# AdaLN transformer block on eight cores: the first group of V summed once for each half of the tokens, and its two banks evicted and waited for apart

## The chip, the cores and the metric

The kernel runs on the 8 cores of one Trainium2 chip, as one launch. The metric is the device time of the slowest core in microseconds (us). The input has four batches of 256 tokens; two cores share a batch. Each core computes the output of its own 128 tokens, and for that the keys and values of all 256 tokens of its batch. The cores don't exchange anything.

## What is computed

For each batch `x` [256, 512] and a conditioning vector `c` [512]:

```python
mod = (silu(c) @ wmod).reshape(6, 512)            # sa, ca, ga, sb, cb, gb
ga, gb = sign(ga) * max(|ga|, 0.25), sign(gb) * max(|gb|, 0.25)
h = layernorm(x) * (1 + ca) + sa
q, k, v = h @ Wq + bq, h @ Wk + bk, h @ Wv + bv   # 512 -> 4096
q, k = rms_norm(q) * gq, rms_norm(k) * gk         # over all 4096 features
attn = softmax(q_head @ k_head.T / sqrt(128))     # 32 heads of 128
x = x + ga * ((attn @ v) @ Wo + bo)
h = layernorm(x) * (1 + cb) + sb
x = x + gb * (h @ W.T + bias + low_rank(h))
```

All of it is float32.

## The kernel before

**Stages.** Up to about 93 us of the span the core forms `h`, and streams Wq and Wk in pairs of heads: queries in plain float32 (line 752), keys from weights that are split into a high and a low part, with three products each (line 757: high by high, high by low, low by high, in the float32r type). From there on come V and attention. This case is about the joint between the two.

**V.** V of 256 tokens by 4096 features is computed in 8 groups of 512 features (`NG = 8`), one group for four heads. Each group is a sum over 4 chunks of the model dimension (`KT = 4`), so that there are 32 chunks c, with group c // 4 and k = c % 4. ScalarE rounds a chunk of Wv to its high part (`hi_wv`, line 345), VectorE forms the low part (`lo_wv`, line 534), and `values(c)` on TensorE (lines 811 to 822) multiplies: for each half t of the tokens (128 each) three products of 512 columns, into the PSUM bank `v_bank[t]`, which is bank 6 for t = 0 and bank 7 for t = 1. When a group's four chunks are in, ScalarE copies bank 6 (`copy_v`, line 380, counted by the semaphore `v_copied`) and VectorE bank 7 (`copy_v`, line 599, counted by `v_copied_dve`). There is one pair of banks, so the first chunk of the next group waits for both copies (lines 816 and 817).

**Norms.** The squares of q and k are summed over partitions by products of one column (`sum_squares`, line 892). VectorE makes from them the reciprocal roots, and TensorE spreads those of the keys over all partitions through diagonal matrices (line 913, counted by `rk_mm`). ScalarE copies the result (`rk`, line 401), and each head's scores are multiplied by it.

**Attention of head n** is a relay of the engines: TensorE scores (line 828), VectorE `maxima` (line 585: scaling and row maximum, then line 588: the negated maximum), ScalarE `exp` (line 385, followed by a read of the row sum), VectorE `normalise` (lines 593 and 595), TensorE transposes (line 839), ScalarE `copy_pT` (line 391), TensorE `weigh` (line 849), ScalarE `copy_o` (line 397), TensorE `project` with Wo (line 857).

**What sets the order.** Every engine's program is written out by hand, and each engine runs its own in order, stopping at semaphore waits. TensorE at the joint: `values(0)`, scores of heads 0 and 1, the sums of squares, `values(1)`, `values(2)`, the diagonals, `values(3)`, `values(4)` (the first chunk of the second group), scores of head 2, `values(5)`, transposes of head 0; then one round for each head n, with the transposes of head n+1, scores of n+3, `values(n + 6)`, weigh n and project n-1. ScalarE: `hi_wv(5)`, `hi_wv(6)`, the copy of `rk`, `copy_v(0)`, `exp(0)`, `exp(1)`, `copy_pT(0)`, `exp(2)`, `hi_wv(7)`. VectorE: `maxima(0)`, `maxima(1)`, `normalise(0)`, `copy_v(0)`, `normalise(1)`, `maxima(2)`, `lo_wv(6)`, `normalise(2)`. SyncE issues all loads of weights from one queue: it sends the load of chunk c of Wv (c from 8 on) when `wv_lo` has reached c - 7, and those of Wo and of the late modulation weights as their slots are given back. GpSimd only sets constants at the start.

After attention, 5 warming products (line 939) bridge a wait of TensorE, and the second layer norm and the feed-forward part follow.

Of the kernel before, what the change touches and what calls it, by code (L numbers as in the profile page):

```python
# [11 lines left out]
B, S, D = 4, 256, 512  # L12
H, HD = 32, 128
INNER = H * HD
P = 128
KT = D // P
# [19 lines left out]
WV_SLOTS = 8  # L36
# [28 lines left out]
def after(eng, sem, n):  # L65
    if n > 0:
        eng.wait_ge(sem, n)


def adaln_block(nc, x, c_col, wmod_early, wmod_late, wk, wq, wv, wo, vecs, rows, w_ffn, lora_a_t, lora_b_t, lora_w, out):  # L70
    ctx = ExitStack()
    with ctx:
        def sb(name, shape, dt=F32):
            return ctx.enter_context(nc.sbuf_tensor(name, shape, dt))

        def sem(name):
            return ctx.enter_context(nc.semaphore(name))
# [9 lines left out]
        hcat = sb("hcat", [P, KT, 2 * S], F32R)  # L87
# [35 lines left out]
        hi_chunk = w_hi[:, :].rearrange(chunk, s=WV_SLOTS)  # L123
        lo_chunk = w_lo[:, :].rearrange(chunk, s=WV_SLOTS)
# [25 lines left out]
        s_bank, t_bank, o_bank, sum_bank, v_bank = bank[0:2], bank[2:4], bank[4], bank[5], bank[6:8]  # L150
# [20 lines left out]
        w_hi_done, w_lo_done = sem("w_hi_done"), sem("w_lo_done")  # L171
        k_mm, k_ready, k_squared, k_summed = sem("k_mm"), sem("k_ready"), sem("k_squared"), sem("k_summed")
        q_mm, q_squared, q_ready, q_summed = sem("q_mm"), sem("q_squared"), sem("q_ready"), sem("q_summed")
        rms_mm, rms_var, rms_root, rms_ready = sem("rms_mm"), sem("rms_var"), sem("rms_root"), sem("rms_ready")
        diag_ready, rk_mm, rk_ready = sem("diag_ready"), sem("rk_mm"), sem("rk_ready")
        wv_hi, wv_lo, v_mm, v_copied, v_copied_dve = (
            sem("wv_hi"), sem("wv_lo"), sem("v_mm"), sem("v_copied"), sem("v_copied_dve"))
# [15 lines left out]
        def k_place(n):  # L193

            j = n % 2
            return k_bank[j if n < 2 else (n // 2 + 1) % BANKS][:, j * S:(j + 1) * S]
# [99 lines left out]
        def _(act):  # L296
# [79 lines left out]
            hi_wv(6)  # L376

            def copy_v(g):
                act.wait_ge(v_mm, KT * (g + 1))
                nc.scalar.activation(v[:, g, 0], v_bank[0][:, :], ACT.Copy).then_inc(v_copied, 1)  # L380

            def exp(n):
                act.wait_ge(negmax_done, n + 1)
                after(act, t_mm, n - PROBS + 1)
                nc.scalar.activation(prob[n % PROBS], scaled[n % 2], ACT.Exp, scale=rms[:, 4, 0:1], bias=negmax[:, n % 2:n % 2 + 1],  # L385
                                     accum_out=rowsum[:, n % 2:n % 2 + 1]).then_inc(exp_done, 1)
# [7 lines left out]
            def copy_o(n):  # L394
# [2 lines left out]
                nc.scalar.activation(oT[:, n % 2], o_place(n), ACT.Identity,  # L397
                                     bias=vec[:, VEC_BV, n:n + 1]).then_inc(o_ready, 1)

            act.wait_ge(rk_mm, 1)  # L400
            nc.scalar.activation(rk[:, :], rk_bank[:, 0:S], ACT.Copy).then_inc(rk_ready, 1)
            copy_v(0)
            exp(0)
            exp(1)
            copy_pT(0)
# [2 lines left out]
            for n in range(H):  # L408
                if n + 1 < H:
                    copy_pT(n + 1)  # L410
                if n + WV_SLOTS < CHUNKS:
                    hi_wv(n + WV_SLOTS)
                if n + AHEAD < H:
                    exp(n + AHEAD)
                if (n + LEAD) % KT == KT - 1 and n + LEAD < CHUNKS:
                    copy_v((n + LEAD) // KT)
                copy_o(n)
# [18 lines left out]
        def _(dve):  # L436
# [21 lines left out]
            for t in range(TT):  # L458
                dve.wait_ge(x_in[t], 16)
                last = nc.vector.bn_stats(stats[:, t, :], x_sb[:, t, :])  # L460
            link(last)
            for t in range(TT):
                last = nc.vector.bn_aggr(mv[:, t, :], stats[:, t, :])
# [117 lines left out]
            def maxima(n):  # L581
                i = n % 2
                dve.wait_ge(s_mm, n + 1)
                after(dve, exp_done, n - 1)
                nc.vector.tensor_tensor_reduce(scaled[i], s_bank[i][:, 0:S], rk[:, :], 1.0, LOWEST, ALU.mult, ALU.max,  # L585
                                               rowmax[:, i:i + 1]).then_inc(max_done, 1)
                dve.wait_ge(max_done, n + 1)
                nc.vector.tensor_tensor(negmax[:, i:i + 1], rowmax[:, i:i + 1], rms[:, 4, 1:2], ALU.mult).then_inc(negmax_done, 1)  # L588

            def normalise(n):  # L590
                i = n % 2
                dve.wait_ge(exp_done, n + 1)
                nc.vector.reciprocal(rowinv[:, i:i + 1], rowsum[:, i:i + 1]).then_inc(inv_done, 1)
                dve.wait_ge(inv_done, n + 1)
                nc.vector.tensor_scalar(prob[n % PROBS], prob[n % PROBS], rowinv[:, i:i + 1], None, ALU.mult).then_inc(prob_ready, 1)

            def copy_v(g):
                dve.wait_ge(v_mm, KT * (g + 1))
                nc.vector.tensor_copy(v[:, g, 1], v_bank[1][:, :]).then_inc(v_copied_dve, 1)  # L599
# [65 lines left out]

            maxima(0)
            maxima(1)
            normalise(0)
            copy_v(0)
            normalise(1)  # L670
            maxima(2)
            lo_wv(6)
# [39 lines left out]
            for j in range(2):  # L712
                dve.wait_ge(x1_mm, j + 1)
                last = nc.vector.bn_stats(stats[:, j, :], x1_bank[j][:, 0:D // 2])
# [16 lines left out]
            for j, cols in enumerate(HALF):  # L731
                last = nc.vector.tensor_tensor(gb_bias[:, cols], x1_bank[j][:, 0:D // 2], gb_bias[:, cols], ALU.add)
# [6 lines left out]
        def _(pe):  # L739
            mm = nc.tensor.matmul  # L740
# [10 lines left out]
            def queries(n, k):  # L751
                return mm(q_place(n), raw_pair[:, SLOT["q", n // 2], n % 2, k, :], h[:, k, 0:OWN], start=k == 0, stop=k == KT - 1)  # L752
# [14 lines left out]
            for k in range(KT):  # L767
                for t in range(TT):
                    last = nc.tensor.transpose(xT_bank[k // 2][:, (k % 2) * S + t * P:(k % 2) * S + (t + 1) * P],
                                               xn[:, t, k * P:(k + 1) * P], ident[:])  # L770
# [4 lines left out]
            for k in range(KT):  # L775
                pe.wait_ge(h_ready, k + 1)
                for n in range(2):
                    last = queries(n, k)
            last.then_inc(q_mm, 1)
            for n in range(2):  # L780
                pe.wait_ge(head_in[0][n], 16)
                for k in range(KT):
                    last = mm(k_place(n), first_k[:, n, k, :], h[:, k, :], start=k == 0, stop=k == KT - 1)
            last.then_inc(k_mm, 1)

            def query_pair(p):
                pe.wait_ge(raw_in[SLOT["q", p]], LANDED["q", p])
                after(pe, q_ready, max(2 * (p - BANKS) + 2, 2) if p >= BANKS - 1 else 0)
                for n in (2 * p, 2 * p + 1):
                    for k in range(KT):  # L790
                        last = queries(n, k)
                last.then_inc(q_mm, 1)
# [15 lines left out]
            key_pair(PAIRS - 1)  # L808
            query_pair(PAIRS - 1)

            def values(c):

                g, k, s = c // KT, c % KT, c % WV_SLOTS
                pe.wait_ge(wv_lo, c + 1)
                if k == 0:
                    after(pe, v_copied, g)
                    after(pe, v_copied_dve, g)
                for t in range(TT):
                    tok, low = slice(t * P, (t + 1) * P), slice(S + t * P, S + (t + 1) * P)
                    for i, (lhs, rhs) in enumerate(((tok, hi_chunk), (low, hi_chunk), (tok, lo_chunk))):  # L820
                        last = mm(v_bank[t][:, :], hcat[:, k, lhs], rhs[:, s], start=k == 0 and i == 0, stop=k == KT - 1 and i == 2)  # L821
                last.then_inc(v_mm, 1)

            def scores(n):
# [68 lines left out]
                return last  # L893

            pe.wait_ge(q_ready, H - 2)
            values(0)
            pe.wait_ge(k_ready, H)
            scores(0)
            scores(1)
# [3 lines left out]
            for t in range(TT):  # L903
# [2 lines left out]
            pe.wait_ge(q_squared, H)  # L906
            sum_squares(TT, [acc_q[:, j * OWN:(j + 1) * OWN] for j in range(2)]
                        + [last_q[:, j * OWN:(j + 1) * OWN] for j in range(HPG)]).then_inc(rms_mm, 1)
            values(1)
            values(2)  # L910
            for t in range(TT):
                pe.wait_ge(diag_ready, t + 1)
                last = mm(rk_bank[:, t * P:(t + 1) * P], ones[:], diag[:, t], start=True, stop=True)
            last.then_inc(rk_mm, 1)
            values(3)
            values(4)
            scores(2)
            values(5)
# [31 lines left out]
            for k in range(KT):  # L950
# [4 lines left out]
                last = mm(rank_bank[:, 0:OWN], lora_a[:, k], h2T[:, k], start=k == 0, stop=k == KT - 1)  # L955
# [63 lines left out]
```

## Time and profile before

| | us |
|---|---|
| median of 3 runs | 228.03 (227.53 to 249.14) |
| the profiled execution, slowest core | 227.54 |
| its span, first to last instruction, core 0 | 225.8 |
| spans of the eight cores | 223.4 to 225.8 |
| TensorE busy, core 0 | 216.2 |
| VectorE busy | 146.4 |
| ScalarE busy | 110.8 |

Time stamps count from the start of a core's own span. In a row of the timeline stand the start, the duration of all instructions that the row merges, the engine, the line, the operation with its output and inputs, and how many there are (x2); in brackets stands the idle time before it and what ended it. PE is TensorE's products, PEld its weight loads, DVE is VectorE, ACT is ScalarE, SPq the queue of SyncE. Products are pipelined: one of 512 columns is shown as 0.39 us long while the next one starts 0.23 us after it. PEclk is the granted clock of TensorE as a share of 2.4 GHz.

### The profile page before, as it was taken

The page shows a single profiled execution, that of the slowest core. Times are in us where ns is not written, and L with a number is a line of the kernel's source. Part 1 is how long each engine was busy: PE and PEld are TensorE (multiplying, and loading weights), DVE is VectorE, ACT ScalarE, POOL GpSimd, SP SyncE. Part 2 cuts the span into 40 slices and gives each one's busy share as a digit, 9 for nine tenths or more (in the row PEclk, how much of TensorE's full clock was granted, in tenths as well). Part 3 has the DMA queues.
Part 4 walks back from the last instruction along what each step waited for, and adds up shares of the span by engine and source line. Part 5 has one row for each costly group of instructions (what it writes and reads, how often), then busy time and mean ns, then how long its engine had stood idle before and what let it go on. Part 6 is the DMA issues. An engine that isn't in the chain of part 4 may idle for free.

```text
span 225.8 us, 3998 instructions; the slowest of 8 cores (223.4 to 225.8 us)
## 1 busy us (share of the span) xinstructions
PE 216.2 (96%) x1366; PEld 185.5 (82%) x1366; DVE 146.4 (65%) x384; ACT 110.8 (49%) x253; POOL 0.9 (0%) x8
## 2 busy tenths in 40 slices
PE   7999899999999999995999999999999999989985
PEld 7999899999999999984877776776777777766865
DVE  1325866787695879744476757865868877665561
ACT  5022545545453355443485655755557665435520
POOL 1000000000000000000000000000000000000000
PEclk9999999999999999979999999999999999999999
DMA  5989878998996991194114599977755913314101
GB/s 94 329 293 293 303 237 265 321 265 253 332 282 200 283 339 34 25 288 154 46 44 148 154 204 356 291 211 238 226 185 142 303 68 96 91 49 101 41 0 46
DMA packets 17011, 43.07 MB, mean 191 GB/s; under 512 B 2144, under 2 KB 2656, under 8 KB 16352
## 3 DMA queue, kind: packets, MB, share of 16 engines
q1 hardware_dynamic: 16704, 42.30, 62.5%
q10 hardware_dynamic: 288, 0.52, 0.9%
q8 instruction: 11, 0.18, 0.4%
q14 instruction: 8, 0.07, 0.1%
HBM read 42.55 MB, written 0.26 MB: 190 GB/s over the span
## 4 chain that ended last, share of the span: by engine, by line
PE 83%; DMA 6%; DVE 3%; SPq 3%; ACT 1%; issue 1%; ACTq 0%; DVEq 0%
PE bank L821 20%; PE bank L757 19%; PE bank L752 11%; PE bank L857 10%; DMA lora_col<-lora_w 6%; PE bank L828 6%; PE bank L849 6%; PE bank L839 3%; PE bank L948 2%; PE bank L892 1%; SPq L226 1%; PE bank L864 1%; SPq L210 1%; PE bank L873 1%; PE bank L881 1%
## 5 line engine op out<-in xcount | busy, mean ns | idle before, releaser
L821 PE MATMUL bank<-w_hi,hcat 128*128 128x512 f32 x128 | 46.4, 444 | 2.5 <-DVE v L599 2.5
L757 PE MATMUL bank<-hcat,w_hi 128*128 128x256 f32 x240 | 44.8, 287 | 0.9 <-DVE w_lo L492 0.9
L757 PEld LDWEIGHTS bank<-hcat,w_hi 128*128 128x128 f32 x240 | 37.2, 191 | 1.1 <-issue 1.1
L757 PE MATMUL bank<-hcat,w_lo 128*128 128x256 f32 x120 | 33.9, 283 | 0.0
L752 PE MATMUL bank<-h,w_raw 128*128 128x128 f32 x256 | 31.2, 275 | 0.0
L821 PEld LDWEIGHTS bank<-w_hi,hcat 128*128 128x128 f32 x128 | 24.4, 194 | 7.6 <-issue 2.9
L752 PEld LDWEIGHTS bank<-h,w_raw 128*128 128x128 f32 x256 | 30.1, 192 | 0.1
L857 PE MATMUL bank<-wo_raw,oT 128*128 128x512 f32 x58 | 29.7, 594 | 0.0
L585 DVE CUSTOM_DVE_ANT_0 work<-bank,rk 128x256 f32<-128x256 f32 x32 | 13.6, 424 | 21.0 <-PE bank L828 18.3
L821 PE MATMUL bank<-w_lo,hcat 128*128 128x512 f32 x64 | 25.7, 402 | 0.0
L391 ACT ACTIVATE work<-bank 128x256 f32<-128x256 f32 x32 | 12.3, 383 | 27.2 <-PE bank L839 27.2
L385 ACT ACTIVATE work<-work,negmax,rms 128x256 f32<-128x256 f32 x32 | 19.2, 600 | 8.9 <-DVE negmax L588 8.7
L757 PEld LDWEIGHTS bank<-hcat,w_lo 128*128 128x128 f32 x120 | 22.9, 191 | 0.0
L839 PEld LDWEIGHTS bank<-ident,work 128*128 128x128 f32 x64 | 8.7, 142 | 16.8 <-issue 11.5
L309 ACT ACTIVATE w_hi<-w_raw 128x1024 fp32r<-128x1024 f32 x14 | 14.8, 1058 | 15.1 <-issue 15.1
L534 DVE TENSOR_TENSOR w_lo<-wv_raw,w_hi 128x512 fp32r<-128x512 f32 x32 | 21.8, 685 | 0.4 <-ACT w_hi L345 0.4
L849 PEld LDWEIGHTS bank<-work,v 128*128 128x128 f32 x128 | 19.0, 190 | 2.9 <-issue 0.6
L487 DVE TENSOR_TENSOR w_lo<-w_raw,w_hi 128x1024 fp32r<-128x1024 f32 x14 | 17.1, 1223 | 4.7 <-ACT w_hi L309 4.7
L849 PE MATMUL bank<-work,v 128*128 128x128 f32 x128 | 19.5, 275 | 0.2 <-ACT oT L397 0.2
L345 ACT ACTIVATE w_hi<-wv_raw 128x512 fp32r<-128x512 f32 x32 | 19.5, 623 | 0.0
L828 PE MATMUL bank<-kT,qT 128*128 128x256 f32 x64 | 18.9, 380 | 0.0
L336 ACT ACTIVATE work<-kT 128x512 f32<-128x512 f32 x15 | 9.4, 626 | 16.0 <-DVE kT L510 16.0
(132 smaller groups left out, 274.6 us busy)
## 6 DMA issues: line engine op xcount, KB each, us to landing
w_raw<-wq SPq DMA_DIRECT2D x16, 512.0 KB, 6.0
wv_raw<-wv SPq DMA_DIRECT2D x32, 256.0 KB, 6.6
wo_raw<-wo SPq DMA_DIRECT2D x32, 256.0 KB, 4.0
w_raw<-wk SPq DMA_DIRECT2D x14, 512.0 KB, 6.6
w_raw<-wmod_late SPq DMA_DIRECT2D x4, 1024.0 KB, 7.8
wv_raw<-wmod_early SPq DMA_DIRECT2D x4, 512.0 KB, 8.8
w_raw<-wk SPq DMA_DIRECT2D x4, 256.0 KB, 13.3
w_raw<-w_ffn SPq DMA_DIRECT2D x1, 1024.0 KB, 10.0
```

The source lines that it names most:

```text
L309: nc.scalar.activation(hi_pair[:, p % SPLIT], raw_pair[:, SLOT["k", p]], ACT.Copy).then_inc(w_hi_done, 2)
L345: nc.scalar.activation(hi_chunk[:, c % WV_SLOTS], raw_chunk[:, c % WV_SLOTS], ACT.Copy).then_inc(wv_hi, 1)
L385: nc.scalar.activation(prob[n % PROBS], scaled[n % 2], ACT.Exp, scale=rms[:, 4, 0:1], bias=negmax[:, n % 2:n % 2 + 1], accum_out=rowsum[:, ...
L487: nc.vector.tensor_tensor(lo_pair[:, p % SPLIT], raw_pair[:, SLOT["k", p]], hi_pair[:, p % SPLIT].bitcast(F32), ALU.subtract).then_inc(w_l ...
L534: nc.vector.tensor_tensor(lo_chunk[:, s], raw_chunk[:, s], hi_chunk[:, s].bitcast(F32), ALU.subtract).then_inc(wv_lo, 1)
L752: return mm(q_place(n), raw_pair[:, SLOT["q", n // 2], n % 2, k, :], h[:, k, 0:OWN], start=k == 0, stop=k == KT - 1)
L757: last = mm(k_place(n), lhs[:, s, n % 2, k, :], hcat[:, k, rhs], start=k == 0 and i == 0, stop=k == KT - 1 and i == 2)
L821: last = mm(v_bank[t][:, :], hcat[:, k, lhs], rhs[:, s], start=k == 0 and i == 0, stop=k == KT - 1 and i == 2)
L828: mm(s_bank[n % 2][:, 0:S], qT[:, n], kT[:, n], start=True, stop=True).then_inc(s_mm, 1)
L839: last = nc.tensor.transpose(t_bank[n % 2][:, k * P:(k + 1) * P], prob[n % PROBS][:, k * P:(k + 1) * P], ident[:])
L849: last = mm(o_place(n), v[:, n // HPG, k, n % HPG * HD:(n % HPG + 1) * HD], pT[n % 2][:, k, :], start=k == 0, stop=k == TT - 1)
L857: mm(sum_bank[:, :], oT[:, n % 2], wo_raw[:, n % WO_RAW], start=n == 0, stop=n == GATED_WO - 1).then_inc(wo_mm, 1)
```

## The change

TensorE no longer walks the first group chunk by chunk with both halves of the tokens. A new `first_values(t, k)` does the three products of one half and one chunk. The places stay the same and each holds as many products as before: where `values(0)` stood, stand half 0 of chunks 0 and 1; where `values(1)` and `values(2)` stood, half 0 of chunks 2 and 3 and half 1 of chunks 0 and 1; where `values(3)` stood, half 1 of chunks 2 and 3. The last product of half 0 counts up a new semaphore `v_first`; the products of half 1 count up `v_mm` as whole chunks did. ScalarE's copy of the first group's bank 6 waits for `v_first` in place of `v_mm`, and stands ahead of the copy of `rk`. VectorE's copy of bank 7 goes ahead of `normalise(0)`. In all later groups the first chunk waits for bank 6's copy ahead of its half 0, and for bank 7's copy ahead of its half 1.

```diff
+        v_first = sem("v_first")
@@ scalar
             def copy_v(g):
-                act.wait_ge(v_mm, KT * (g + 1))
+                if g:
+                    act.wait_ge(v_mm, KT * (g + 1))
+                else:
+                    act.wait_ge(v_first, 1)
                 nc.scalar.activation(v[:, g, 0], v_bank[0][:, :], ACT.Copy).then_inc(v_copied, 1)
@@
+            copy_v(0)
             act.wait_ge(rk_mm, 1)
             nc.scalar.activation(rk[:, :], rk_bank[:, 0:S], ACT.Copy).then_inc(rk_ready, 1)
-            copy_v(0)
             exp(0)
@@ vector
             maxima(0)
             maxima(1)
+            copy_v(0)
             normalise(0)
-            copy_v(0)
             normalise(1)
@@ tensor
+            def value_products(c, t):
+                k, s = c % KT, c % WV_SLOTS
+                tok, low = slice(t * P, (t + 1) * P), slice(S + t * P, S + (t + 1) * P)
+                for i, (lhs, rhs) in enumerate(((tok, hi_chunk), (low, hi_chunk), (tok, lo_chunk))):
+                    last = mm(v_bank[t][:, :], hcat[:, k, lhs], rhs[:, s], start=k == 0 and i == 0, stop=k == KT - 1 and i == 2)
+                return last
+
+            def first_values(t, k):
+
+                pe.wait_ge(wv_lo, k + 1)
+                last = value_products(k, t)
+                if t:
+                    last.then_inc(v_mm, 1)
+                elif k == KT - 1:
+                    last.then_inc(v_first, 1)
+
             def values(c):
 
-                g, k, s = c // KT, c % KT, c % WV_SLOTS
+                g, k = c // KT, c % KT
                 pe.wait_ge(wv_lo, c + 1)
-                if k == 0:
-                    after(pe, v_copied, g)
-                    after(pe, v_copied_dve, g)
                 for t in range(TT):
-                    tok, low = slice(t * P, (t + 1) * P), slice(S + t * P, S + (t + 1) * P)
-                    for i, (lhs, rhs) in enumerate(((tok, hi_chunk), (low, hi_chunk), (tok, lo_chunk))):
-                        last = mm(v_bank[t][:, :], hcat[:, k, lhs], rhs[:, s], start=k == 0 and i == 0, stop=k == KT - 1 and i == 2)
+                    if k == 0:
+                        pe.wait_ge(v_copied_dve if t else v_copied, g)
+                    last = value_products(c, t)
                 last.then_inc(v_mm, 1)
@@
-            values(0)
+            first_values(0, 0)
+            first_values(0, 1)
             pe.wait_ge(k_ready, H)
             scores(0)
             scores(1)
...
-            values(1)
-            values(2)
+            first_values(0, 2)
+            first_values(0, 3)
+            first_values(1, 0)
+            first_values(1, 1)
             for t in range(TT):
                 pe.wait_ge(diag_ready, t + 1)
                 last = mm(rk_bank[:, t * P:(t + 1) * P], ones[:], diag[:, t], start=True, stop=True)
             last.then_inc(rk_mm, 1)
-            values(3)
+            first_values(1, 2)
+            first_values(1, 3)
             values(4)
             scores(2)
             values(5)
```

## Rows read from the trace of the kernel before

**Rows 1.** The page: busy time of TensorE, and the chain that ended last

```profile
PE 216.2 (96%) x1366; PEld 185.5 (82%) x1366; DVE 146.4 (65%) x384; ACT 110.8 (49%) x253; POOL 0.9 (0%) x8
...
PE 83%; DMA 6%; DVE 3%; SPq 3%; ACT 1%; issue 1%; ACTq 0%; DVEq 0%
```

**Rows 2.** Waits of TensorE over core 0's span: total us, times, longest

```profile
PE bank L821 <- DVE v L599: 2.5, 1, 2.5
...
PE bank L839 <- DVE mod L664: 1.0, 1, 1.0
```

**Rows 3.** Timeline of core 0 around TensorE's hole, 102 to 109 us

```profile
102.94 0.38 ACT L401 ACTIVATE rk<-bank 128x256 f32<-128x256 f32 x1 [1.93 <-PE bank L913]
...
103.90 0.40 PE L821 MATMUL bank<-w_lo,hcat 128*128 128x512 f32 x1
103.93 0.16 DVE L588 TENSOR_TENSOR negmax<-rowmax,rms 128x1 f32<-128x1 f32 x1
104.00 0.42 DVE L585 CUSTOM_DVE_ANT_0 work<-bank,rk 128x256 f32<-128x256 f32 x1
...
104.33 0.60 ACT L380 ACTIVATE v<-bank 128x512 f32<-128x512 f32 x1 [1.01 <-PE bank L821]
...
104.47 0.16 DVE L588 TENSOR_TENSOR negmax<-rowmax,rms 128x1 f32<-128x1 f32 x1
104.83 0.59 ACT L385 ACTIVATE work<-work,negmax,rms 128x256 f32<-128x256 f32 x1
...
105.54 0.16 DVE L593 RECIPROCAL rowinv<-rowsum 128x1 f32<-128x1 f32 x1 [0.92 <-ACT work L385]
105.74 0.35 DVE L595 TENSOR_SCALAR work<-work,rowinv 128x256 f32<-128x256 f32 x1
...
106.01 0.68 DVE L599 COPY v<-bank 128x512 f32<-128x512 f32 x1
...
106.84 0.70 PE L821 MATMUL bank<-w_hi,hcat 128*128 128x512 f32 x2 [2.54 <-DVE v L599]
...
107.61 0.62 PE L821 MATMUL bank<-w_hi,hcat 128*128 128x512 f32 x2
...
108.30 0.59 PE L828 MATMUL bank<-kT,qT 128*128 128x256 f32 x2
```

**Rows 4.** The same timeline ahead of the hole, and behind it

```profile
97.88 0.70 PE L821 MATMUL bank<-w_hi,hcat 128*128 128x512 f32 x2
...
99.47 0.63 PE L821 MATMUL bank<-w_lo,hcat 128*128 128x512 f32 x1
...
99.88 1.13 ACT L345 ACTIVATE w_hi<-wv_raw 128x512 fp32r<-128x512 f32 x2
...
109.47 0.69 DVE L534 TENSOR_TENSOR w_lo<-wv_raw,w_hi 128x512 fp32r<-128x512 f32 x1
...
110.80 0.81 PE L821 MATMUL bank<-w_hi,hcat 128*128 128x512 f32 x2
```

**Rows 5.** Core 0 in stretches: busy us of each engine, PEclk, DMA share, GB/s

```profile
98.00:102.30 4.30, 4.30 (x13) 3.35 (x13) 2.29 (x11) 2.73 (x5) 0.00 (x0) 0.60 0.95 249
104.00:108.00 4.00, 1.46 (x7) 1.02 (x6) 2.13 (x9) 1.76 (x5) 0.00 (x0) 1.00 0.10 38
```

**Rows 6.** Spans and granted clocks of three of the eight cores

```profile
core 0: 225.8 us, clock 0.992
core 1: 225.2 us, clock 0.992
...
core 6: 223.4 us, clock 1.000
```

**Rows 7.** Timeline of core 6 over the same work

```profile
96.95 0.70 PE L821 MATMUL bank<-w_hi,hcat 128*128 128x512 f32 x2
...
100.44 0.38 ACT L401 ACTIVATE rk<-bank 128x256 f32<-128x256 f32 x1 [0.36 <-PE bank L913]
```

**Rows 8.** Core 1 behind the hole, in one stretch (columns as in rows 5)

```profile
104.50:108.80 4.30, 4.30 (x13) 3.36 (x13) 1.25 (x5) 0.00 (x0) 0.00 (x0) 0.62 0.00 0
```

## The prediction

> **What bounds the kernel now.** I read first the shares of busy time and the chain that ended last. TensorE is busy for 96% of the span, and the chain lies on it for 83% [rows 1]. So no other engine bounds the kernel as a whole, and an edit pays only where it shortens TensorE's program or closes a hole in it. Second come TensorE's waits [rows 2]. Over the whole span its longest one is a single wait of 2.5 us before the products of V, ended by VectorE's copy. The diff touches this wait and no other of that list. Third comes the timeline around it [rows 3], where the reader can see why it is so long. The last product of the first group starts at 103.90. From 104.30 TensorE stands still, and resumes at 106.84. ScalarE copies bank 6 at once, from 104.33. VectorE should copy bank 7, but its program has `normalise(0)` ahead of that copy, and `normalise(0)` needs `exp(0)`, which stands behind ScalarE's own copy. So VectorE idles for 0.92 us, normalises (105.54 to 106.09), copies from 106.01, and TensorE follows 0.83 us after the copy's start. The hole is a detour through three engines.
>
> **The change part by part.** The diff has four parts.
>
> *Half 0 first, and its own semaphore.* TensorE's places keep their product counts (6, then 12, then 6). Chunks 1 and 3 are wanted earlier than before, but VectorE's low part of chunk 3 is made before the sums of squares begin, so neither waits. Half 0 is complete after the sixth of the twelve middle products. These begin at 97.88; the fifth and sixth lie at the half clock, the sixth starting at about 99.47 and ending at about 100.1 [rows 4]. Twelve products in a row now go to one bank in place of three. Inside a half three already go to one bank at the same step as across banks: from 107.61, three take the 0.69 us up to the scores at 108.30 [rows 3], so I take 0 for this. Four more satisfied waits stand between products; that same stretch to 108.30 has such waits at its end and keeps 0.23 us a product, so 0 again.
>
> *ScalarE's copy moves ahead of `rk`.* ScalarE has `hi_wv(5)` and `hi_wv(6)` until 101.01 [rows 4]. Then comes the copy of bank 6, 101.0 to 101.6, in the 1.93 us that it idled before `rk` at 102.94 [rows 3]. Hidden, with 1.3 us to spare. Where the clock stays high, as on core 6, ScalarE idled only 0.36 us there [rows 7], and the 0.6 us of the copy, of which the next instruction overlaps some 0.1 (104.33 to 104.83), push `rk` and both maxima by 0.1 to 0.25 us. No DMA is issued by either engine in this place. The copies of group 0 leave the place behind `rk`, so `exp(0)` starts with its maximum, at about 104.2 in place of 104.83.
>
> *VectorE's copy moves ahead of `normalise(0)`.* It now waits for the last product of half 1. Ahead of it stand the two maxima; the second ends with the negation that starts at 104.47 [rows 3]. Bank 7 was complete by 104.33, where ScalarE's copy got the same signal. So the new wait costs nothing, and queued behind it are only the two normalisations. The copy can start between 104.33 (bank complete) and 104.63 (negation's end). After such a negation the next VectorE instruction starts 0.07 to 0.10 us after its start, as the negation at 103.93 is followed by the second maximum at 104.00; I take 104.55. TensorE resumes 0.83 us after the copy's start: 105.38, with bounds 105.16 and 105.46. The normalisations follow at about 105.2 to 106.3, and their first user, the transposes, stands behind nine products of V and the scores of head 2, about 107.9. Covered by more than a microsecond and a half.
>
> *The wait is split.* `values(4)` starts its half 0 at 104.13, since bank 6 has long been copied. Its three products (0.69 us, last one ended by about 105.0) now lie inside the old hole. Left is a hole of some 0.4 us, again before a copy of VectorE, and then three products rather than six. In the seven later groups both copies are done before the next group's turn, since the list of TensorE's waits [rows 2] has no second wait of this kind: gain 0. A wait inside a chunk, had it to restart the pipe each time, would cost at most the slow start seen after the hole: 0.70 us for a merged pair against 0.62 [rows 3], 0.08 us, times 7 = 0.56. I take 0, as satisfied waits show no such step elsewhere.
>
> *The sum.* Before, half 1 of `values(4)` started at 107.61 [rows 3]. Now it starts at 105.38, with 0.08 for the slow start: 107.61 - 105.38 - 0.08 = 2.15 us earlier. Bounds: 2.37 (copy as early as it can be, no slow start: 107.61 - 105.16 is 2.45, less 0.08), and 1.38 if half 0 found no cover (106.84 - 105.46), less 0.56 for the split waits, so 0.8.
>
> *Does it reach the end?* What follows moves along with TensorE. The closest cover behind is VectorE's low part of chunk 6, started at 109.47, 0.69 long, wanted by the products at 110.80: 0.64 us of slack [rows 4]. It hangs on the scores of head 2, which move 2.15 earlier themselves, and VectorE's queue before it is free by 106.3 against the 106.8 at which those scores arrive. SyncE's load of chunk 14 hangs on chunk 6's low part and leaves 2 us earlier too. Only the loads issued at about 93 us (Wv chunks 8 to 13, the first late modulation weights) are fixed in time; the DMA engines are busy for 0.95 of 98 to 102.3 us but 0.10 of 104 to 108 [rows 5], so they have landed before 108 and are used from 112 on. All later loads are sent as TensorE gives slots back.
>
> The profiled execution took 227.54 us: 225.8 of span and 1.7 around it. Less 2.15 that is 225.4. The median of the runs is 228.03, which would make 225.9. I put **225.6 us** between them, 1.0% below the median. About 2% is what a measurement of this kernel can tell from no change, so this gain lies inside that bound.
>
> **The clock.** Seven of the eight cores have a mean clock of 0.992, and core 6, with 1.000, ends 2.4 us before core 0 [rows 6]. Core 0 runs the middle products at a mean of 0.60 of full clock [rows 5], right after the sums of squares with their one-column products. Core 1 has its low stretch behind the hole, at 0.62 [rows 8]. Its price: core 0 takes 5.06 us from 97.88 to `rk` at 102.94 [rows 3, 4], core 6 takes 3.49 (96.95 to 100.44) [rows 7], so 1.57 us. On core 1, 0.38 x 2 x 4.30 = 3.27 us lie at the half level of 1.2 GHz, and half of them are lost, 1.6 us [rows 8]. With the hole down to 0.4 us, cores like core 1 may win these 1.6 us as well. That doesn't show in the time: core 1 is at 225.2 and core 0 at 225.8, and core 0 pays its 1.57 ahead of the hole and keeps paying it. The slowest core then is core 0 with 225.8 - 2.15 = 223.65 of span.
>
> The Trainium skill (TensorE: Matmul & The Clock Gate, Terms) puts the loss at the throttled time times the share of pulses withheld. For core 0's stretch this would be an estimate of 3.44 x 0.5 = 1.7 us, against the 1.57 that the two cores show. The same page (Part 1) has the gate fall after idleness as much as after sparse work, and core 1 agrees; by it alone the change would be worth 2.15 + 1.6 on a core whose only low stretch follows the hole.
>
> **The rivals.**
>
> A, *no core pays at the sums either*. If in the new kernel's executions all eight cores pass the sums of squares at full clock, the slowest loses its 1.57 too: 225.4 - 1.6 = 223.8. For it: cores 1 and 6 passed them at full clock. Against it: that stretch of the program is untouched, and core 0 shows that one core in eight is enough.
>
> B, *the gain is given back*. The 2.15 us arrive at a queue that doesn't move along, VectorE's relay before chunk 6 or a load later on, and another wait takes 1 to 2 us. Then 226.5 to 227.5, taken as 227.0. For it: VectorE's slack there is just 0.64 us. Against it: everything found in that relay hangs on TensorE.
>
> C, *slower, by the clock*. Core 0's low stretch lasts on instead of ending near 102. The hole goes, and the products that fill the time run at 1.2 GHz. Each microsecond of products at that level costs half a microsecond, so to eat 2.15 us it must last 4.3 us longer than the 3.4 of now; at twice its length (3.4 us more, 1.7 lost) the time is 227.1, and from beyond that point it decides: three times its length gives 225.4 + 3.4 = 228.8. For it: the low level follows what TensorE did just before, and that now differs from 98 us on in order. Against it: count and size of the products up to 104 us are the same, and after them TensorE is busier than before.
>
> D, *the change doesn't do what it says*: bank 7's copy stays late because VectorE waits for something else, such as a maximum pushed back by `rk`. On core 6 that is 0.25 us at most, so the saving is still 1.9: 225.7. It lies within the forecast.
>
> **How the numbers follow.** The forecast has 0.81, with D's 0.05 in it, own range 225.0 to 226.5. A: 0.06, at 223.8. B: 0.10, at 227.0. C: 0.03, at 228.8. The range of 224.5 to 227.2 leaves out A, C and some of B, and it holds the bounds of the sum (227.54 - 2.37 = 225.2, 227.54 - 0.8 = 226.7). Faster by over 2% means below 223.5: rival A on a quick chip, 0.03. Slower by over 2% means above 232.6: only C at its worst, 0.01. The rest, 0.96, is within 2%.
>
> **What would show it right or wrong.** Right: TensorE's wait for VectorE's copy shrinks from 2.5 to about 0.4 us, with half 0 of `values(4)` ahead of it; ScalarE's copy of bank 6 starts at about 101.0 on a core that is low at the sums; VectorE's copy starts less than 0.1 us after the second negation; the scores of head 2 start near 106.15; the span of the slowest core is near 223.7; cores without the low stretch at the sums show a clock of 1.000. Wrong: a new wait of TensorE above 0.3 us between 106 and 116 us (B), a mean clock of the slowest core below 0.99 (C), `rk` more than 0.3 us later after the diagonals than now, or a wait before the second half of a later group.

## The result, and the profile after the change

The changed kernel takes 0.9863 of the time before (95% interval 0.9834 to 0.9891). That is 3.1 us less; the prediction had 2.15. The medians of all 17 runs of each kernel are 226.41 and 229.61 us; the 228.03 that the prediction started from came from the first three. The interval lies clear of 1, but the gain is below the 2% that count as a clear one here. Left out of every comparison are executions that took over 1.5% longer than the fastest of their kernel, such as six of the changed kernel's, with 245.8 to 246.6 us and a granted clock of 0.87 on two cores. The profiled execution took 225.09 us, with a span of 223.3 on its slowest core against 225.8 before.

First the waits of TensorE in the changed kernel, core 0, whole span (total us, times, longest).

```profile
PE bank L766 <- POOL ident L293: 1.7, 1, 1.7
PE bank L856 <- DVE mod L668: 1.0, 1, 1.0
...
PE bank L819 <- DVE v L603: 0.3, 1, 0.3
```

The wait of 2.5 us that led this list [rows 2] is down to 0.3, and no new one has come up. Next the timeline of core 0 around the place, after the change; its counterpart is [rows 3].

```profile
100.39 0.57 ACT L384 ACTIVATE v<-bank 128x512 f32<-128x512 f32 x1
...
102.42 0.38 ACT L406 ACTIVATE rk<-bank 128x256 f32<-128x256 f32 x1 [1.46 <-PE bank L933]
...
103.60 0.61 PE L819 MATMUL bank<-w_hi,hcat 128*128 128x512 f32 x2
103.60 0.60 ACT L389 ACTIVATE work<-work,negmax,rms 128x256 f32<-128x256 f32 x1 [0.80 <-DVE negmax L592]
...
103.94 0.16 DVE L592 TENSOR_TENSOR negmax<-rowmax,rms 128x1 f32<-128x1 f32 x1
104.02 0.69 DVE L603 COPY v<-bank 128x512 f32<-128x512 f32 x1
...
104.76 0.73 PE L819 MATMUL bank<-w_hi,hcat 128*128 128x512 f32 x2 [0.32 <-DVE v L603]
...
105.56 0.60 PE L845 MATMUL bank<-kT,qT 128*128 128x256 f32 x2
```

ScalarE copies bank 6 inside its old idle time, 1.5 us ahead of `rk`. Half 0 of `values(4)` begins at 103.60 with no wait. VectorE's copy starts 0.08 us after the second negation, and half 1 follows at 104.76. This core came to the middle products 0.53 us earlier than the core shown before (97.35 against 97.88 [rows 4]), so the scores of head 2 at 105.56 stand for 106.09 there, against 108.30: 2.21 us earlier, where the sum had 2.15.

The rest of the gain shows in the spans and mean granted clocks of the cores, after the change; compare [rows 6].

```profile
core 0: 223.3 us, clock 0.992
core 1: 220.8 us, clock 1.000
core 2: 222.0 us, clock 1.000
core 3: 221.5 us, clock 1.000
core 4: 223.0 us, clock 0.992
core 5: 222.3 us, clock 1.000
core 6: 221.5 us, clock 1.000
core 7: 222.5 us, clock 0.992
```

Before, seven of eight cores were below full clock, now three. Core 1 won 4.4 us, core 0 only 2.5.

### The profile page after: what moved, and what is told of

Same layout as the page of the kernel before. It is cut to its first block, busy times and chain, and to the rows that moved or that the text cites. A ratio compares the mean times of both kernels' runs of the same rounds, so it can differ in the third digit from the quotient of the medians.

```text
span 223.3 us, 3998 instructions; the slowest of 8 cores (220.8 to 223.3 us)
## 1 busy us (share of the span) xinstructions
PE 216.2 (97%) x1366; PEld 185.5 (83%) x1366; DVE 146.7 (66%) x384; ACT 110.6 (50%) x253; POOL 0.9 (0%) x8
## 4 chain that ended last, share of the span: by engine, by line
PE 83%; DMA 6%; DVE 4%; SPq 3%; issue 1%; ACT 1%; DVEq 0%; ACTq 0%
PE bank L819 20%; PE bank L761 19%; PE bank L756 11%; PE bank L874 10%; PE bank L845 6%; DMA lora_col<-lora_w 6%; PE bank L866 6%; PE bank L856 3%; PE bank L969 2%; SPq L227 1%; PE bank L909 1%; PE bank L890 1%; SPq L211 1%; PE bank L898 1%; DVE work L589 1%
## 5 line engine op out<-in xcount | busy, mean ns | idle before, releaser
L395 ACT ACTIVATE work<-bank 128x256 f32<-128x256 f32 x32 | 12.3, 383 | 26.0 <-PE bank L856 26.0
```

## The experiments

Two numbers are read from each. The first is from the traces: the time from the first one-column product to the scores of head 2, on cores at full clock (before 11.44 us, changed 9.24). For core 6 before the change the rows are these:

```profile
94.35 0.28 PE L892 MATMUL bank<-ones,early 128*128 128x1 f32 x2
...
105.79 0.59 PE L828 MATMUL bank<-kT,qT 128*128 128x256 f32 x2
```

and for core 2 after it, with VectorE's copy between them:

```profile
94.99 0.28 PE L909 MATMUL bank<-ones,early 128*128 128x1 f32 x2
...
102.69 0.68 DVE L603 COPY v<-bank 128x512 f32<-128x512 f32 x1
...
104.23 0.59 PE L845 MATMUL bank<-kT,qT 128*128 128x256 f32 x2
```

The second is the share of cores whose mean clock is below full, over the timed executions that the comparisons use: before 314 of 432 (73%), 75 of them below 0.99, which means two low stretches or a doubled one; changed kernel, in its two sets of runs, 64 of 128 (50%), and 3 below 0.99. A mean of 0.999 counts as full (on core 1 of chunk_order only the last 0.3 us of the span are low). The mean doesn't say where a low stretch lies. In the 14 kept traces 6 of the 112 cores have one elsewhere than at this joint, four of them at 145 to 146 us, at the end of a wait of TensorE of 2.4 to 3.8 us. Theory 1 of the expectations says that part of the gain came by the clock.

**copy_first**, one part of the change alone:

```diff
             maxima(1)
+            copy_v(0)
             normalise(0)
-            copy_v(0)
```

> The kernel before with one edit: VectorE copies bank 7 ahead of normalise(0); chunk order, the joint wait and ScalarE's order stay. Both theories: VectorE's copy starts about 0.08 us after the second negation, TensorE's hole shrinks from 2.54 to about 1.1 us, and the scores of head 2 come 1.46 us earlier on every core. Theory 1 (part of the gain of the change comes by the clock: the long hole is followed by a stretch at 1.2 GHz on the cores that were at full clock at the sums of squares, a shorter hole is not): cores 1, 3, 5 and the like show a mean clock of 1.000 in place of 0.992, and the time falls by 1.46 plus 0.5 to 1.2 us, some 2.0 to 2.6 in all, ratio about 0.990. Theory 2 (the clock has no part, every core gains the same by the shorter hole): 1.5 us, ratio about 0.9935, and as many cores with 0.992 as before.

Measured: 9.97 us, so 1.47 earlier, and ratio 0.991 (0.9877 to 0.9942), some 2.1 us. 39 of 80 cores below full clock, 49% and not 73%. The time lies where theory 1 has it, though the interval reaches theory 2's 0.9935; the share of cores is what tells them apart (on the same chip the kernel before has 171 of 232, 74%).

**split_wait**, another part alone:

```diff
-                if k == 0:
-                    after(pe, v_copied, g)
-                    after(pe, v_copied_dve, g)
                 for t in range(TT):
+                    if k == 0:
+                        after(pe, v_copied_dve if t else v_copied, g)
```

> The kernel before with one edit: the first chunk of a group waits for bank 6's copy ahead of half 0 and for bank 7's copy ahead of half 1. Both theories: half 0 starts when ScalarE's copy is done, 0.77 us after TensorE stopped, and half 1 when VectorE's copy is done as before; the scores of head 2 come 0.69 us earlier. The hole is broken in two of about 0.8 and 1.0 us. Theory 1 (clock): fewer cores with a low stretch behind the hole, and 0.7 plus up to 0.9 us less, ratio 0.993 to 0.997. Theory 2: 0.7 us less, ratio 0.997. If a wait inside a chunk cost anything in the seven later groups, the gain would be below 0.7.

Measured: 10.68 us, 0.76 earlier; two waits of 0.8 and 0.7 us on core 0; ratio 0.9954 (0.9924 to 0.9984); 50 of 88 cores below full clock (57%). A split wait costs nothing in the later groups that the trace shows: from the scores of head 2 to the end core 0 needs 117.7 us here, core 6 before the change 117.6. The interval holds both theories' times.

**filled_hole**, the clock by itself. The hole's length is kept, and it is filled with products that nothing reads:

```diff
             values(3)
+            for i in range(5):
+                mm(bank[4][:, 0:D // 2], ident[:], kT[:, 0, :], start=True, stop=True)
             values(4)
```

> The kernel before with five extra products of 256 float32 columns on constant data into a bank that is free there, between values(3) and values(4); nothing reads them. They take about 2.1 us and end before VectorE's copy does, so the start of values(4) and the length of the relay stay as they were; only TensorE isn't idle. Theory 1 (clock): the cores that were at full clock at the sums keep it behind the hole, mean clock 1.000 on them, and the time falls by 0.5 to 1.2 us, ratio 0.995 to 0.998. Theory 2: ratio 1.000, nothing gained.

Measured: ratio 0.9965 (0.9934 to 0.9995), 36 of 80 cores below full clock (45%), one below 0.99. The timeline of a core that passed the sums at full clock, core 3:

```profile
101.91 2.32 PE L917 MATMUL bank<-kT,ident 128*128 128x256 f32 x10
...
103.79 0.68 DVE L599 COPY v<-bank 128x512 f32<-128x512 f32 x1
...
104.62 0.70 PE L821 MATMUL bank<-w_hi,hcat 128*128 128x512 f32 x2 [0.38 <-DVE v L599]
```

and its stretches (columns as in [rows 5]):

```profile
102.00:106.00 4.00, 3.62 (x17) 2.82 (x16) 1.93 (x8) 1.76 (x5) 0.00 (x0) 1.00 0.56 215
106.00:110.00 4.00, 4.00 (x22) 3.33 (x21) 1.86 (x7) 1.69 (x6) 0.00 (x0) 1.00 0.16 47
```

The way from the sums to the scores of head 2 is 11.42 us, as long as before, and the clock behind it is 1.00 where core 1 had 0.62 [rows 8]. Of the four cores that passed the sums at full clock none fell behind the filled hole; before the change three of four did. The kernel did some 2.2 us more work on TensorE (2.54 less 0.38) and got faster by some 0.8 us. The time alone is thin evidence, as its interval ends at 0.9995 and the medians of all runs (228.59 of 12, 229.18 of 29) are 0.6 us apart; with 45% of the cores below full clock against 74% it shows the clock's part, and theory 2 falls.

**joint_wait**, the split undone in the changed kernel:

```diff
-                for t in range(TT):
-                    if k == 0:
-                        pe.wait_ge(v_copied_dve if t else v_copied, g)
+                if k == 0:
+                    pe.wait_ge(v_copied, g)
+                    pe.wait_ge(v_copied_dve, g)
+                for t in range(TT):
                     last = value_products(c, t)
```

> The changed kernel with one part undone: the first chunk of every later group waits for both copies ahead of half 0. Both theories: half 0 of values(4) loses its cover, TensorE's wait grows from 0.32 to about 1.1 us, and the scores of head 2 come 0.75 us later than in the changed kernel, 1.46 earlier than before. Theory 1: the clock part of the gain stays, so about 2.3 us less than before, ratio 0.990. Theory 2: the ratio is 0.9935, at most 1.5 us less than before.

Measured: 10.00 us (0.76 later than the changed kernel), TensorE's wait 1.1 us, ratio 0.9899 (0.9859 to 0.9938), 17 of 40 cores below full clock. The path is as expected and the time is theory 1's, though the interval holds theory 2's 0.9935 too; as in copy_first, the share of cores speaks for theory 1.

**chunk_order**, copy_first and split_wait together in the kernel before, without the order of halves:

> The kernel before with VectorE's copy ahead of normalise(0) and with the split wait, but the first group still chunk by chunk and ScalarE's copy still behind rk: all of the change but its order of halves. Half 0 of values(4) can then start only when ScalarE's copy is done, 0.77 us after TensorE stopped, and half 1 follows without a wait, because VectorE's copy ends at about the same time. Theory of the prediction: the scores of head 2 come 1.77 us earlier than before, so the order of halves is worth 2.21 - 1.77 = 0.44 us; with the clock's share of about 1.1 us the ratio is 0.9875. Rival: the order of halves does most of it, because a hole of 0.8 us still ends in low stretches: ratio 0.992 and as many cores below full clock as before (74%).

Measured: 9.66 us, 1.78 earlier, so halves are worth 0.42 us by the trace. Ratio 0.9914 (0.9883 to 0.9944), just short of the expected 0.9875, with 27 of 48 cores below full clock (56%), none below 0.99. The path is as expected; the time is nearer to the rival's, whose share of 73% isn't seen. What took the missing 0.9 us isn't settled by these runs.

**rk_first**, ScalarE's order altered in the changed kernel:

```diff
             hi_wv(5)
-            hi_wv(6)
...
-            copy_v(0)
             act.wait_ge(rk_mm, 1)
             nc.scalar.activation(rk[:, :], rk_bank[:, 0:S], ACT.Copy).then_inc(rk_ready, 1)
+            copy_v(0)
             exp(0)
             exp(1)
+            hi_wv(6)
```

> The changed kernel with ScalarE's order altered: hi_wv(5), copy of rk, copy of bank 6, exp(0), exp(1), hi_wv(6). It tests the price that the change put on cores at full clock, where hi_wv(6) and the copy of bank 6 stand between the diagonals and rk. Theory: there rk starts 0.1 us earlier than in the changed kernel, and so do the maxima and VectorE's copy; the copy of bank 6 is still done before half 0 of values(4). Ratio to before 0.985 to 0.987, not to be told from the changed kernel by time, only in the trace. Rival: the late hi_wv(6) delays the low part of chunk 6 and TensorE waits for it: a new wait ahead of values(6), ratio 0.989 or more.

Measured: 9.25 us, VectorE's copy 7.69 us after the first sum against 7.70, ratio 0.9888 (0.985 to 0.9926). A miss for the theory: there was no 0.1 us to win, and the time lies above its 0.985 to 0.987, which the interval holds. Nor did the rival's wait appear.

**Where the remaining low stretches come from.** Three kernels put denser work between the one-column products, one doubled them. *between_sums*:

```diff
+            first_values(0, 2)
             pe.wait_ge(q_summed, NG - 1)
...
-            first_values(0, 2)
             first_values(0, 3)
```

> The changed kernel with three of the middle products of V (half 0 of chunk 2) moved between the sums of squares of k and those of q. Theory 1 (the low stretches that are left come from the run of one-column products): with that run broken, fewer than 48% of the cores lie below full clock, down to perhaps 20%, worth up to 1 us on the slowest core. Theory 2 (they don't come from it): the share stays at 48%. Both: the sums of q end 0.7 us later, and ScalarE then has hi_wv(5), hi_wv(6) and the copy of bank 6 ahead of rk, so rk comes about 0.7 us later than in the changed kernel on cores at full clock, and TensorE's wait grows from 0.32 to about 1.0 us. Ratio to before 0.985 (theory 1) or 0.989 (theory 2).

Measured: 10 of 40 cores below full clock, TensorE's wait 1.0 us as expected, ratio 0.9878 (0.9834 to 0.9922), between the two theories' times. *between_rk*, the same with the order of rk_first:

> The same with ScalarE's order of rk_first, so that rk doesn't stand behind hi_wv(6) and the copy of bank 6. Theory 1: the saving of the clock comes without a price, TensorE's wait stays at 0.3 to 0.5 us, ratio to before 0.982, some 1 us faster than the changed kernel. Theory 2: as the changed kernel, ratio 0.986, with 48% of the cores below full clock.

Measured: wait 0.3 us, but 17 of 40 cores below full clock (42%), ratio 0.9871 (0.9834 to 0.9907). The two kernels with one break have 27 of 80 cores below full clock together, so one break isn't enough. *spread_sums* breaks it twice, at no cost behind it (from the first product of V to the scores of head 2 core 1 needs 11.58 us, core 2 of the changed kernel 11.57):

```diff
             first_values(0, 0)
-            first_values(0, 1)
             pe.wait_ge(k_ready, H)
-            scores(0)
-            scores(1)
...
             for t in range(TT):
                 sum_squares(t, [squares[:, j * S + t * P:j * S + (t + 1) * P] for squares, j in ((acc_k, 0), (last_k, 0), (last_k, 1))])
+                if t == 0:
+                    first_values(0, 1)
+            scores(0)
+            scores(1)
```

> The changed kernel with work that stood ahead of the sums of squares put between them: half 0 of chunk 1 between the two token halves of the sums of k, and the scores of heads 0 and 1 between the sums of k and of q. The last sum ends at the same time, and the places behind it are untouched. Theory 1 (the low stretches that are left come from the unbroken run of one-column products): the share of cores below full clock falls under 35%, the slowest core gains 0.3 to 1 us, ratio to before 0.982 to 0.985. Theory 2 (they have another cause): 48% as in the changed kernel, and the same time, ratio 0.986.

Measured: 0 of 40 cores below full clock. Its time is 0.9856 of before (0.981 to 0.9902); the changed kernel on the same chip gave 0.9881 (0.9822 to 0.994). *spread_more* keeps these two breaks, makes the second longer by half 0 of chunk 2, and takes the order of rk_first on ScalarE:

> The same, with half 0 of chunk 2 between the sums as well, and ScalarE's order of rk_first. Theory 1: fewer cores below full clock still, under 20%, ratio to before 0.980 to 0.983, and no core more than 1.6 us behind the others by its clock. Theory 2: 48%, ratio 0.986.

Measured: 6 of 48 cores, as theory 1 has it, but ratio 0.9872 (0.9822 to 0.9921), which misses its 0.980 to 0.983. In the profile core 5 still has its low stretch right at the sums. And *double_sums* forms each sum twice:

```diff
-                for j, block in enumerate(blocks):
-                    last = mm(rms_bank[:, i:i + 1], block, ones[:, 0:1], start=j == 0, stop=j == len(blocks) - 1)
+                for again in range(2):
+                    for j, block in enumerate(blocks):
+                        last = mm(rms_bank[:, i:i + 1], block, ones[:, 0:1], start=j == 0, stop=j == len(blocks) - 1)
```

> The changed kernel with each sum of squares formed twice, the second time over the first with the same result: 48 one-column products in place of 24, some 2.6 us more. Theory 1: nearly every core falls to the half clock behind them, over 85% below full clock, and the time is 2.6 us plus 0.5 to 1.5 us above the changed kernel's. Theory 2: 2.6 us more, 48% below full clock.

Measured: ratio 1.0143 (1.0087 to 1.02), 32 of 32 cores below full clock, 27 of them below 0.99. The time is 6.0 us above that of *changed_again* below, where theory 1 had 3.1 to 4.1. Its 0.5 to 1.5 us for the clock were too little: in the profile five cores have a low stretch of twice the length, and core 7 one of three times. The stretch behind the doubled sums on core 4:

```profile
98.00:103.00 5.00, 5.00 (x20) 4.61 (x21) 1.28 (x8) 1.57 (x3) 0.00 (x0) 0.50 0.60 185
```

All 5 us lie at 1.2 GHz. *changed_again* was the yardstick of this group:

> The changed kernel once more, as the yardstick for the next three on the same chip. From the sum of the traces so far: scores of head 2 start 9.24 us after the first one-column product on cores at full clock and 10.81 on cores low at the sums; about 48% of the cores below full clock; ratio to before 0.986.

Measured: 9.24 and 10.81 to 10.83 us as expected, 22 of 40 cores below full clock, ratio 0.9881. So the run of one-column products is the cause of most of the low stretches that the change leaves: with the run broken twice 6 of 88 cores have one (0 of 40 in spread_sums, 6 of 48 in spread_more), with it doubled every core. Two breaks make the stretch rare and don't rule it out.

**Why a full clock on all cores brings so little.** spread_sums loses no core to the clock, and yet isn't clearly faster than the changed kernel. Its spans:

```profile
core 0: 223.5 us, clock 1.000
core 1: 221.9 us, clock 1.000
...
core 6: 221.1 us, clock 1.000
core 7: 224.0 us, clock 1.000
```

Waits of core 0 from 93 us on:

```profile
DVE early L608 <- DMA w_raw<-wmod_late: 3.4, 1, 3.4
...
PEld bank L819 <- DVE w_lo L538: 1.5, 1, 1.5
...
PE bank L819 <- ACT v L384: 1.1, 1, 1.1
```

and its chain from 127 us on:

```profile
127.02 12.27 DMA w_raw<-wmod_late
...
139.34 0.37 issue
139.71 0.42 DVE work L589
```

At 139 us VectorE waits for the second load of the late modulation weights, 12.3 us after its issue. Its queue holds the maxima and the low parts, so a wait of 3.4 us there becomes 1.1 us on TensorE. Cores 0 and 7 of spread_sums have it; from their first product of V to the end they need 131.0 and 130.6 us, the other six 129.0 to 129.8. In the changed kernel's second profile core 4 has it too (3.7 and 1.4 us) and is the slowest at 224.6. No core of the traces before or right after the change waits longer than 2.2 us for that load (seven of eight cores wait 1.5 to 2.1 us already before it), and on none does TensorE wait for it. The wait isn't the change's alone: in filled_hole, whose path to the scores of head 2 is as long as before, VectorE of core 7 waits 5.0 us and TensorE 2.7 in the profiled execution of 231.2 us, and this core is its slowest with 229.4. Over all kept traces TensorE loses 0.4 us or more in this way on 4 of 40 cores of kernels made from the one before, and on 12 of 72 of those made from the changed one; whether the earlier issue of the load makes it more frequent is open. The loads at the start add a spread of their own: core 7 of spread_sums begins V at 93.38, core 6 at 92.08, and VectorE waited 4.2 and 2.8 us for `x`.

## Why the prediction was right, and where it was not

- *The number.* The gain of 3.1 us lies beyond the sum's upper bound of 2.37, and the step that failed is the clock's, below. That 225.6 came close to the mean of the compared executions, 226.0, is in part luck: the kernel before takes 229.3 on that mean, so the forecast started 1.3 us too low and took off too little.
- *The hole and its detour.* As said. 2.21 us by the trace against a sum of 2.15 with bounds of 0.8 and 2.37. The parts alone measured 1.47 (copy first; the sum had 105.38 for 106.84, 1.46), 0.76 (split alone, expected 0.69) and 1.78 (both).
- *VectorE's copy.* 0.08 us after the second negation, as taken. The hole left is 0.32 us and not 0.4, since the copy released TensorE 0.74 us after its start where 0.83 was taken; half 1 then took 0.80 us up to the scores, where 0.77 was taken.
- *ScalarE's copy ahead of `rk`.* Hidden on core 0. For cores at full clock the prediction had `rk` and both maxima 0.1 to 0.25 us later. Core 2 now has `rk` 6.11 us after its first sum, core 6 before had it after 6.09: 0.02. That term was too large, and rk_first confirms that nothing is to be had there.
- *Split waits in the later groups, order within a bank, loads in the queue.* Taken as 0, and nothing shows against it.
- *The clock.* Here a step failed: "That doesn't show in the time". The prediction saw that cores like core 1 would win the 1.6 us, but took the time to hang on core 0 alone, from one execution. That execution, at 227.54 us, is as quick as the fastest of the 17 of the kernel before (227.53), and none of its cores is below 0.99. Of 29 other executions of the kernel before 26 have such a core, and in 22 it is the slowest one, as a core would be that pays at the sums and again behind the hole. In 11 of the changed kernel the slowest core is below 0.99 once. The slowest core averages 227.50 us in the 29, and the cores at full clock 223.92; in the 11 they are 224.22 and 221.73. The cores at full clock moved by 2.19 us, which is the hole; the slowest moved by 3.28. The 1.1 us between is put down to the clock. The size is rough: by the same means filled_hole's cores at full clock stand at 224.44, half a microsecond above those before though their path is as long. filled_hole gives 0.8 us for the clock by itself, copy_first 0.6 (2.1 less 1.47), chunk_order only 0.2.
- *Rivals.* A, no core low at the sums, did not come about by the change. spread_sums makes it so for all cores, and gains not 1.6 us but 0.6 against changed_again (0.9881 less 0.9856 of 229 us), which the intervals don't tell from nothing. C, a low stretch of twice the length, exists: core 3 of copy_first has it at 0.51 of full clock from 98 to 104.5 us. In the changed kernel it is rare: none of the 16 profiled cores has it, and 3 of 128 are below 0.99, by it or by two stretches. B, a wait downstream that takes the gain back, was seen on 1 core of the changed kernel's 16 profiled ones; its place is the load of the late modulation weights, which the prediction had set aside as moving along. D, bank 7's copy held up by a later maximum, didn't come about: `rk` is 0.02 us later.

## What to carry to other kernels

When a wait is put ahead of an engine, look at which instructions stand ahead of the releasing one on its engine: moving the copy of bank 7 two instructions up gave two thirds of the path's gain, and half of a chunk's products placed inside the hole the rest. On several cores the time is that of the slowest, so an event that hits each core by chance (here half or three quarters of them, for 1.6 us) counts by how often it hits, over many executions, not by whether the slowest core of one profile shows it. One profile can be an unusually quick execution, as here. Sparse TensorE work, such as the one-column products, can be broken up by dense work that is due anyway; here that left 6 of 88 cores below full clock in place of half of them, but the 0.6 us that came with it in spread_sums isn't told from nothing.

## What the runs showed of the chip

A hole of 2.54 us on TensorE was followed by the half clock on three of the four cores that came to it at full clock, and with five products that nothing reads in the hole on none of four; the kernel got faster (0.9965). Holes of 1.1 us or less were followed by it on no profiled core. The one-column products (24 in the trace, as each of the 12 float32 products is recorded twice) in one run of 2.6 us were followed by it on 7 of the changed kernel's 16 profiled cores, the same 24 in three runs of 0.6, 0.6 and 1.3 us on 6 of 88, and 48 on all of 32. One low stretch at the sums cost 1.57 us (9.27 less 7.70 us from the first sum to VectorE's copy, cores 0 and 2 of the changed kernel), and the doubled one of core 3 in copy_first 3.2 (10.87 less 7.69). The Trainium skill (TensorE: Matmul & The Clock Gate, Terms) gives the throttled time times the share of pulses withheld, an estimate of 1.7 us by core 0's stretch [rows 5]; the measured 1.57 us is a little lower.
